# Centring and key sums moved to TensorE, and six weighings to VectorE, in a two-layer retention and mixture-of-experts kernel

## The edit

- The down weights are loaded untransposed and multiplied on the chip by the centring matrix (`centre_down`, nine products in three groups, copied out twice by ScalarE and once by VectorE). The rows of the second layer's result then have mean zero; the `bn_stats`, `bn_aggr` and subtraction of VectorE are replaced by a square with sum on ScalarE (`var_y2`).
- For sequence 0 of block 1 the sum over key dimensions is made by TensorE (`sum_terms`, eight products with the identity after the one between the blocks), in place of two `reduce` of VectorE; its outer products are laid out the other way round.
- Six of the 16 weighings are made by VectorE straight out of the spread's bank (`weigh_dve`), with no copy by ScalarE.
- The token statistics of block 1 go from VectorE to ScalarE; the queries are rotated without decay, so that two of the four tables go, and the epsilon is scaled instead (`head_eps`); logits in two instructions for both sequences, routing in four products instead of six, `turn_comb` as one-pass products.
- The first gate and up products wait for the high parts of the rows alone. The third load is split in two. Nine of 16 calls of `warm` go, and the order of the stages is new on all engines.

```diff
-TABLE_ON_DVE = ((0, 0), (0, 1))
+TABLE_ON_DVE = (0,)
...
+SUM_ON_PE = (0,)
...
+WEIGHED = [(b, n) for b in range(B) for n in range(1, UNITS)]
+IN_BANK = ((0, 3), (0, 6), (1, 2), (1, 4), (1, 6), (1, 8))
...
-    decay = np.stack([1.0 / grow, grow], axis=1)
+    decay = np.stack([1.0 / grow, EPS / grow ** 2], axis=1)
...
-        project.0.1 warm.0 project.1.0 warm.0 sum_kv prefix.0.0.0 project.1.1 project_v.1 prefix.0.0.1 prefix.0.1.0
-        prefix.0.1.1 turn_q centre_wo inter prefix.1.0.0 turn_ret.0.0 prefix.1.0.1 project_out.0.0 prefix.1.1.0 warm.1
-        warm.1 turn_ret.0.1 project_out.0.1 prefix.1.1.1 turn_xm.0.0 warm.1 warm.1 warm.1 warm.1 turn_xm.0.1 warm.1
-        route.0 gate.0.0 up.0.0 turn_ret.1.0 turn_ret.1.1 gate.0.1 up.0.1 gate.0.2 up.0.2 project_out.1.0
...
+        project.0.1 project.1.0 sum_kv prefix.0.0.0 project_v.1 prefix.0.0.1 prefix.0.1.0 prefix.0.1.1 centre_wo
+        project.1.1 centre_down.0 prefix.1.0.0 prefix.1.0.1 turn_ret.0.0 prefix.1.1.0 project_out.0.0 turn_q
+        turn_ret.0.1 prefix.1.1.1 inter project_out.0.1 sum_terms.0 turn_xm.0.0 centre_down.1 turn_xm.0.1
+        centre_down.2 gate.0.0 route.0 turn_ret.1.0 up.0.0 turn_ret.1.1 up.0.1 gate.0.1 gate.0.2 up.0.2
...
-        apply.0.1.1 head_recip.0.0 reduce.0.1.0 scale_heads.0.0 reduce.0.1.1 apply.1.0.0 head_var.0.1 reduce.1.0.0
-        head_recip.0.1 apply.1.0.1 scale_heads.0.1 y_recip.0.0 apply.1.1.0 first_residual.0.0 reduce.1.0.1
-        reduce.1.1.0 y_recip.0.1 ln2_recip.0.0 first_residual.0.1 norm_x1.0.0 apply.1.1.1 ln2_recip.0.1
-        xm_high_dve.0.0 norm_x1.0.1 reduce.1.1.1 xm_high_dve.0.1 xm_low.0.0 xm_low.0.1 head_var.1.0 head_var.1.1
...
+        rotate_sum.0.0 outer_dve.0.0.1 rotate.0.1 mask_kv rotate_sum.0.1 apply.0.0.0 reduce.0.0.0 apply.0.0.1
+        x_recip.1 apply.0.1.0 reduce.0.0.1 apply.0.1.1 head_var.0.0 reduce.0.1.0 head_recip.0.0 reduce.0.1.1
+        scale_heads.0.0 rotate.1.1 head_var.0.1 rotate_sum.1.1 head_recip.0.1 apply.1.0.0 scale_heads.0.1 apply.1.0.1
+        y_recip.0.0 apply.1.1.0 first_residual.0.0 apply.1.1.1 reduce.1.1.0 y_recip.0.1 ln2_recip.0.0
+        first_residual.0.1 norm_x1.0.0 reduce.1.1.1 ln2_recip.0.1 xm_high_dve.0.0 norm_x1.0.1 head_var.1.0 xm_low.0.0
+        head_var.1.1 xm_high_dve.0.1 xm_low.0.1 head_recip.1.0 head_recip.1.1 scale_heads.1.0 scale_heads.1.1 logits.0
+        best.0 score_gap.0 hidden.0.0 best_index.0 one_hot.0 hidden.0.1 hidden.0.2 take_down_dve first_residual.1.0
...
-        outer_pool.1.1.0 gate_low.0 outer_pool.1.1.1 up_low.0 up_low.1 gate_low.1 hot_weights.0 combine.0
...
+        outer_pool.0.1.0 outer_pool.0.1.1 rotate_pool rotate_pool_sum head_eps.1 outer_pool.1.0.0 outer_pool.1.0.1
+        outer_pool.1.1.0 outer_pool.1.1.1 gate_low.0 up_low.0 gate_low.1 up_low.1 hot_weights.0 combine.0
...
+            def sum_terms(r):
+
+                pe.wait_ge(sems["qt_sb"], 1)
+                pe.wait_ge(sems["kvs_done"], 1)
+                pe.wait_ge(sems["const_ident"], 1)
+                pe.wait_ge(*applied(1, r))
+                pe.wait_ge(*applied(1, 1, r))
+                terms = qs[1][:, r, 0:D * DH].rearrange("p (h u v) -> p u h v", u=DH, v=DH)
+                mm(result(1, r), q_t[:, r, :], kv_sum[:, r, :], start=True, stop=False)
+                for u in range(DH):
+                    m = mm(heads(result(1, r)), ident[:, :], terms[:, u, :, :], start=False, stop=(u == DH - 1))
+                m.then_inc(sems["sum_ps"], 1)
...
+            def centre_down(i):
+
+                pe.wait_ge(sems["ld_downs"], 16)
+                pe.wait_ge(sems["const_centre"], 1)
+                if i == 0:
+                    pe.wait_ge(sems["k_sb"], 1)
+                    pe.wait_ge(sems["v_sb"], upto("v_sb", 1))
+                elif i == 1:
+                    pe.wait_ge(sems["wd_act"], 1)
+                else:
+                    pe.wait_ge(*applied(1, R - 1))
+                for j in range(THIRD):
+                    m = mm(bank_w[i][:, tile(j)], d_in[:, tile(i * THIRD + j)], centre[:, :], start=True, stop=True)
+                m.then_inc(sems["wd_ps"], 1)
...
+            def split_product(dst, high, low, b, n):
+                cols = tile(n)
 
                 mm(dst, low[:, cols], xm_hi[b][:, :], start=True, stop=False)
                 mm(dst, high[:, cols], xm_hi[b][:, :], start=False, stop=False)
+                if n == 0:
+                    pe.wait_ge(sems["xmlo_done"], upto("xmlo_done", b))
                 return mm(dst, high[:, cols], xm_lo[b][:, :], start=False, stop=True)
...
             def route(b):
                 pe.wait_ge(sems["xmlo_done"], upto("xmlo_done", b))
                 pe.wait_ge(sems["gate_lo"], 1)
                 for r in range(R):
-                    dst, hi, lo = scores(b, r), xm_hi[b][:, tile(r)], xm_lo[b][:, tile(r)]
-                    mm(dst, hi, w_gate[1][:, 0:E], start=True, stop=False)
-                    mm(dst, hi, w_gate[0][:, 0:E], start=False, stop=False)
-                    m = mm(dst, lo, w_gate[0][:, 0:E], start=False, stop=True)
+                    dst, hi, lo = scores(b)[:, r, :], xm_hi[b][:, tile(r)], xm_lo[b][:, tile(r)]
+                    mm(dst.rearrange("p (k e) -> p k e", e=E), hi, w_gates[:, :, 0:E], start=True, stop=False)
+                    m = mm(dst[:, 0:E], lo, w_gate[0][:, 0:E], start=False, stop=True)
                 m.then_inc(sems["lg_ps"], 1)
 
             def turn_comb(b):
                 pe.wait_ge(sems["clo_done"], upto("clo_done", b))
                 pe.wait_ge(sems["lg_sb"], upto("lg_sb", b))
                 for r in range(R):
-                    m = nc.tensor.transpose(bank_turn[b][0][:, tile(r)], comb_2[b][:, r, :].bitcast(fp32), ident[:, :])
+                    m = mm(bank_turn[b][0][:, tile(r)], comb_2[b][:, r, :], ident_r[:, :], start=True, stop=True)
                 m.then_inc(sems["ct_ps"], 1)
...
             def gate(b, n):
                 m = b * UNITS + n
                 if n == 0:
-                    pe.wait_ge(sems["xmlo_done"], upto("xmlo_done", b))
+                    for r in range(R):
+                        pe.wait_ge(*high_part(b, r))
...
-                    pe.wait_ge(sems["cbc_done"], upto("cbc_done", b, j))
+                    pe.wait_ge(*spread_read(*WEIGHED[b * PAIRS + j - 1]))
...
+            def x_total():
+                act.wait_ge(sems["ld_fourth"], 16)
+                for r in range(R):
+                    i = activate(x_copy[:, r, :], tokens[1][:, tile(r)], Identity, accum_out=x_sum[:, r:r + 1])
+                i.then_inc(sems["x_total"], 1)
...
+            def x_squares():
+                act.wait_ge(sems["x_centre"], 1)
+                for r in range(R):
+                    i = activate(x_dev[:, r, :], tokens[1][:, tile(r)], Square, scale=D ** -0.5, bias=x_off[:, r:r + 1],
+                                 accum_out=x_var1[:, r:r + 1])
+                i.then_inc(sems["x_squares"], 1)
...
 
                 act.wait_ge(sems["inter_ps"], 1)
-                activate(qs[1][:, :, :].rearrange("p r (n u) -> p r n u", u=DH + 1)[:, :, :, DH],
-                         bank_q[:, R * P:].rearrange("p (r n) -> p r n", r=R), Copy).then_inc(sems["inter_sb"], 1)
+                for r in range(R):
+                    if r not in SUM_ON_PE:
+                        i = activate(qs[1][:, r, :].rearrange("p (n u) -> p n u", u=DH + 1)[:, :, DH], bank_q[:, tile(R + r)], Copy)
...
+            def take_down(i):
+                act.wait_ge(sems["wd_ps"], i + 1)
+                activate(w_down[:, i * THIRD * D:(i + 1) * THIRD * D], bank_w[i][:, 0:THIRD * P], Copy).then_inc(sems["wd_act"], 1)
...
+            def var_y2(b, r):
+                for t in range(R):
+                    if t == r or bank_out[b][t] is bank_out[b][r]:
+                        act.wait_ge(sems[f"down_ps{t}"], upto(f"down_ps{t}", b))
+                variance(y2_v[b], r, y2_sq[b], bank_out[b][r][:, tile(r)], root_eps[:, :]).then_inc(sems["y2_var"], 1)
...
-                if b > 0:
+                if b > 0 and (b - 1, j + 1) not in IN_BANK:
                     act.wait_ge(*weight_used(b - 1, j + 1))
                 activate(cbc[j][:, :], bank_c[:, 0:N], Copy).then_inc(sems["cbc_done"], 1)
...
 
             k = heads(qk[b][KEYS][:, r, :])[:, h * HH:(h + 1) * HH, :]
             values_h = heads(values_of)[:, h * HH:(h + 1) * HH, :]
+            at_k, at_v = (3, 2) if keys_outside(b, r) else (2, 3)
             return engine.tensor_tensor(
-                kv[b][r][h][:, :].rearrange("p (h v u) -> p h v u", v=DH, u=DH),
-                k.unsqueeze(2).broadcast_to([P, HH, DH, DH]), values_h.unsqueeze(3).broadcast_to([P, HH, DH, DH]), ALU.mult)
+                kv[b][r][h][:, :].rearrange("p (h x y) -> p h x y", x=DH, y=DH),
+                k.unsqueeze(at_k).broadcast_to([P, HH, DH, DH]), values_h.unsqueeze(at_v).broadcast_to([P, HH, DH, DH]), ALU.mult)
...
                 if b == 0:
                     dve.wait_ge(sems["ld_second"], 16)
```

(75 more changed lines are left out.)

275 lines of the change are left out of this document (151 added, 124 removed).

## What the kernel has to compute

```python
# x: (16, 256, 128); h = 16 heads of dh = 8; _layernorm has no gain and no offset
def _L0_attn_ref(x, WQ, WK, WV, WO, gamma, beta):
    Q, K = xpos_rotate(einsum('bsd,hud->bshu', x, WQ)), xpos_rotate(einsum('bsd,hud->bshu', x, WK))
    V = einsum('bsd,hud->bshu', x, WV)
    QK = einsum('bihd,bjhd->bhij', Q, K)
    scale = 1.0 - 2.0 ** (-5.0 - arange(h))
    QKD = QK * decay_mask(s, scale)[None]          # scale ** (i - j) for j <= i, else 0
    R = einsum('bhij,bjhd->bihd', QKD, V).reshape(b, s, d)
    return group_norm(R, gamma, beta, h) @ WO

def _moe_forward(flat):                            # 16 experts of 64, the best 2, one shared of 128
    logits = flat @ router_w.T
    topk_scores, topk_idx = top_k(logits + router_bias, 2)
    combine = scatter(softmax(topk_scores), topk_idx)
    hidden = silu(einsum('nd,kde->nke', flat, gate_proj)) * einsum('nd,kde->nke', flat, up_proj)
    out = einsum('nk,nkd->nd', combine, einsum('nke,ked->nkd', hidden, down_proj))
    return out + (silu(flat @ sh_gate.T) * (flat @ sh_up.T)) @ sh_down.T

x = x + _layernorm(_L0_attn_ref(_layernorm(x), ...))
x = x + _layernorm(_moe_forward(_layernorm(x)))
```

## Where the time went without the edit

| what | us |
|---|---|
| median of 3 runs | 57.52 (57.17 to 57.86) |
| the profiled execution: its own time | 57.63 |
| its span in the profile, slowest core | 55.9 (all cores 55.2 to 55.9) |
| TensorE busy, share of the span | 47.8, 86% |
| VectorE busy | 37.4, 67% |
| ScalarE busy | 32.4, 58% |
| GpSimd busy | 37.4, 67% |
| chain that ended last: TensorE, VectorE | 52%, 27% of the span |

### Profiler output for the unedited kernel

The page is one execution under the profiler, slowest core; times in us unless marked ns, Lnnn a source line. Parts: engine busy times, 40 slices in busy tenths (PEclk is TensorE's granted clock), DMA queues, the critical chain, the costliest instruction groups (busy, mean ns, idle before and its releaser), DMA issues.

```text
span 55.9 us, 1156 instructions; the slowest of 8 cores (55.2 to 55.9 us)
## 1 busy us (share of the span) xinstructions
PE 47.8 (86%) x318; PEld 40.8 (73%) x318; DVE 37.4 (67%) x129; ACT 32.4 (58%) x104; POOL 37.4 (67%) x64
## 2 busy tenths in 40 slices
PE   1999998999879968487999999999999999999200
PEld 1997887574453543467899998999999999999100
DVE  0350999999999999998945872585113177655940
ACT  0091027239864739946998968759568447490400
POOL 5870937998899999079118599855997779681000
PEclk9999999999999999999999999999999999999996
DMA  0698899930000000000000000000000000000202
GB/s 0 141 278 185 271 243 323 310 125 7 0 0 0 6 0 0 0 18 0 0 0 0 0 0 0 6 12 0 0 0 0 0 0 0 0 0 0 86 13 94
DMA packets 1286, 2.96 MB, mean 53 GB/s; under 512 B 256, under 2 KB 512, under 8 KB 1280
## 3 DMA queue, kind: packets, MB, share of 16 engines
q1 hardware_dynamic: 1152, 2.89, 18.1%
q10 hardware_dynamic: 128, 0.00, 0.1%
HBM read 2.63 MB, written 0.26 MB: 52 GB/s over the span
## 4 chain that ended last, share of the span: by engine, by line
PE 52%; DVE 27%; DMA 8%; issue 5%; DVEq 1%; SPq 1%; ACT 1%; ACTq 0%
DMA second<-in_second 8%; PE state L596 7%; DVE ret_sb L882 4%; PE state L585 4%; DVE qs L868 4%; PE state L528 4%; PE state L529 4%; PE state L530 4%; PE bank_v L596 4%; PE state L471 2%; DVE bank_v L882 2%; PE bank_q L528 2%; PE bank_k L528 2%; PE bank_k L530 2%; PE bank_k L529 2%
## 5 line engine op out<-in xcount | busy, mean ns | idle before, releaser
L758 ACT ACTIVATE cbc<-state 128x256 f32<-128x256 f32 x16 | 6.1, 382 | 4.5 <-PE state L585 4.4
L471 PE MATMUL state<-kv,upto_now 128*128 128x512 f32 x16 | 8.0, 603 | 0.3 <-POOL kv L778 0.3
L778 POOL TENSOR_TENSOR kv<-qk,v 128x512 f32<-128x512 f32 x7 | 7.3, 1065 | 1.4 <-ACT v L657 1.3
L1135 POOL TENSOR_TENSOR part<-sil,cbc 128x256 f32<-128x256 f32 x8 | 5.8, 734 | 1.7 <-ACT cbc L758 1.6
L1135 POOL TENSOR_TENSOR hid<-part,cbc 128x256 f32<-128x256 f32 x8 | 5.7, 732 | 0.4 <-ACT cbc L758 0.2
L596 PE MATMUL state<-w_down,hid 128*128 128x128 f32 x36 | 5.9, 275 | 0.0
L976 DVE TENSOR_TENSOR hid<-state,part 128x256 f32<-128x256 f32 x8 | 3.4, 422 | 3.4 <-POOL part L1135 1.5
L528 PE MATMUL state<-xm_hi,w_up 128*128 128x256 f32 x18 | 5.7, 314 | 0.0
L868 DVE TENSOR_TENSOR qs<-state,qk 128x512 f32<-128x512 f32 x8 | 5.4, 675 | 0.0
L585 PE MATMUL state<-comb_t,sel 128*128 128x256 f32 x16 | 5.3, 333 | 0.0
L420 PE MATMUL state<-zeros 128*128 128x128 f32 x18 | 4.1, 397 | 1.2 <-POOL zeros L1014 1.2
(11 more groups left out here) (191 smaller groups left out, 148.9 us busy)
## 6 DMA issues: line engine op xcount, KB each, us to landing
g_in<-in_gates SPq DMA_DIRECT2D x1, 584.0 KB, 7.6
u_in<-in_ups SPq DMA_DIRECT2D x1, 576.0 KB, 9.2
w_down<-in_downs SPq DMA_DIRECT2D x1, 576.0 KB, 10.1
third<-in_third SPq DMA_DIRECT2D x1, 320.0 KB, 5.4
second<-in_second SPq DMA_DIRECT2D x1, 257.0 KB, 4.4
first<-in_first SPq DMA_DIRECT2D x1, 256.0 KB, 2.7
result<-x SPq DMA_DIRECT2D x2, 128.0 KB, 2.1
early<-in_third ACTq DMA_DIRECT2D x1, 0.2 KB, 2.3
```

What stands on the lines that cost most here:

```text
L471: mm(state[r][:, half(h)], upto_now[:, :], kv[b][r][h][:, :], start=True, stop=True).then_inc(sems["pre_ps"], 1)
L778: return engine.tensor_tensor(kv[b][r][h][:, :].rearrange("p (h v u) -> p h v u", v=DH, u=DH), k.unsqueeze(2).broadcast_to([P, HH, DH, DH] ...
L1135: tt(dst[:, :], other[:, :], cbc[n - 1][:, :], ALU.mult).then_inc(weight_used(b, n)[0], 1)
```

## On the chip

Run time went down by 2.3%.

| what | before | after |
|---|---|---|
| median | 57.55 us | 56.28 us (56.15 to 57.18) |
| ratio | | 0.977, interval 0.974 to 0.980 |
| the profiled execution: its own time | 57.63 us | 56.16 us |
| its span, slowest core (all cores) | 55.9 (55.2 to 55.9) | 54.4 (53.9 to 54.4) |
| busy: TensorE, VectorE, ScalarE, GpSimd | 47.8, 37.4, 32.4, 37.4 us | 48.0, 36.0, 33.0, 31.6 us |

A forecast was written before the change was run, and what follows sets the result against it. VectorE was taken to bound the kernel up to 25.5 us, then TensorE to about 51 us. Earlier start 2.0, fewer products 0.3 and end chain 0.3 made 2.6 us, less 0.4 for waits: 55.3 us, between 54.3 and 56.8.

The forecast's parts named there:

- the waits that it gives back: 0.4 us returned for waits an earlier TensorE will meet: first silu behind its table load, one spread bank freed by two engines.
- head sums: Two head sums moved ahead of the gates, counted as 0.4 us against the earlier start of TensorE.
- Net start: 2.0 us earlier: TensorE's full stretch, from 25.5 us before, was to start 2.0 us earlier, mainly through work taken off VectorE.
- the gates' shorter wait: Before the first gate product: gates wait for the high parts of the rows only, 0.4 us gained.
- The 0.9 us that the prediction put on statistics and one table: VectorE, first layer: loses its tokens' statistics and one table, together about 0.9 us by durations in the trace.
- The 0.3 us for the centring products in front of the gate: TensorE, just before the gate: the last three centring products were to lose about 0.3 us.
- TensorE works without a gap: From 25.5 to about 51 us TensorE was taken as full at full clock, with VectorE and GpSimd having spare time.
- 0.3 us for fewer products: TensorE's full stretch: fewer routing and turning products were to give 0.3 us.
- The weighings should bring almost nothing: Six weighings taken from GpSimd and copies taken from ScalarE were to bring almost nothing themselves during TensorE's full stretch.
- The end chain: Kernel's end: one residual of 0.34 us leaves the chain, variance on ScalarE costs about what statistics did; 0.3 us gained.
- the strongest way to slower: Without dummy products TensorE idles before the gates, clock falls, 4.5 us of products double: 59.4 us; slower by over 1% 0.06.

## Looking back

### Why the prediction was partly right

Forecast was 55.3 us (54.3 to 56.8) and faster; measured was 56.28 us against 57.55, ratio 0.977. Direction and range held, but the gain was 1.3 us where 2.2 was forecast, and much of the way to it was wrong. That the time came within the range owes something to chance: the largest term, an earlier TensorE, hardly came, and an earlier first silu, which the prediction names only among the waits that it gives back, made up for part of it.

**The main cause.** The kernel is faster because ScalarE comes to the second layer earlier. The first silu of the second layer starts 0.89 us earlier (27.14 to 26.25 us, medians over the cores), and the chain behind TensorE's last product is 0.33 us shorter (1.70 to 1.37): 1.2 of the 1.3 us. The test is a run that delays it: with two idle copies in front of the silu table the first silu came 0.65 us later and TensorE ended 0.60 us later, though its first product moved by only 0.05 us. The run delays all that ScalarE does from there on, so it shows ScalarE's list from the first silu to be what TensorE keeps its distance to, and not the one silu by itself. In that run, in the kernels before and after, in the kernel before with only the routing made cheaper and in the kernel after with one ScalarE copy made earlier, TensorE's last product ends 24.3 to 24.4 us after the start of the first silu. That the old and the new order agree in this is a balance and no rule: with the weighings back on GpSimd the distance was 25.95 us, with the centring taken out and the clock held 25.11. The silu waits for the table load of 1.28 us, and that for the last root of the first layer's head variances, which ended at 25.72 us before and at 24.83 after. ScalarE's timeline (start, duration, line) of core 4 shows the row of steps, first in the kernel before:

```profile
25.21 0.51 ACT L698 ACTIVATE gn_s<-gn_v,ln_e 128x16 f32<-128x16 f32 x2 [0.54 <-DVE gn_v L886]
25.74 1.28 ACT L623 ACT_TABLE_LOAD   x1
27.03 0.20 ACT L623 ACTIVATE scrap<-zeros 128x1 f32<-128x1 f32 x1
27.14 0.37 ACT L764 ACTIVATE sil<-bank_q 128x256 f32<-128x256 f32 x1
```

And in the kernel after:

```profile
24.54 0.31 ACT L794 ACTIVATE gn_s<-gn_v 128x16 f32<-128x16 f32 x2
24.86 1.28 ACT L697 ACT_TABLE_LOAD   x1
26.15 0.20 ACT L697 ACTIVATE scrap<-zeros 128x1 f32<-128x1 f32 x1
26.26 0.37 ACT L868 ACTIVATE sil<-bank_q 128x256 f32<-128x256 f32 x1
```

What made that root early is the key sum moved to TensorE, and by the traces the head sums put ahead of the gates. With the two reductions back on VectorE, and products of zeros to hold the clock, the first silu started at 27.57 us, 1.3 us later, and the ratio was 1.015 (the other 0.9 us of that loss came behind the silu, where VectorE's scaling of heads ran into a GpSimd instruction). The root ended 1.19 us after VectorE's last high part before and 0.09 us after it in the new order; no run moved the head sums alone.

**"Net start: 2.0 us earlier" failed.** The step took VectorE's busy time for the length of the first layer, so that work removed would be time removed. The first product came 0.12 us earlier. Of the terms only the gates' shorter wait came as forecast: from the end of the last high part to the first product it took 0.45 us before and 0.12 after. The last high part itself ended 0.21 us later (24.53 and 24.74 us). From VectorE's first token statistics to its last high part it took 19.09 us before and 19.13 after, while VectorE's busy time in it fell from 19.0 to 18.0 us. By the records of one core each, reductions (1.36 us) and statistics (0.54 us) went; a sum over the value weights (0.19 us) moved ahead of the stretch; head sums (0.45 us) and a low part (0.20 us) moved in front of the last high part; 0.95 us of idle time came in four gaps, at places where VectorE waited for ScalarE or TensorE or, once for 0.32 us, for nothing that the profile shows; the rest is single instructions that last slightly longer. The key sum's move did bring 1.3 us in the new order, the other changes and waits took it back. The 0.9 us that the prediction put on statistics and one table is what the statistics alone last (0.88 us by their durations, and 0.54 by their spacing, which is what leaves the list); the table stood ahead of the first statistics, and these did not start earlier without it: at 5.36 us before, at 5.62 after. In the new list the sum over the value weights stands before them, and on most cores it waits until 5.41 us for a TensorE product behind the seven dummy products at the start; no run changed that. The 0.3 us for the centring products in front of the gate was not lost: without them the first product started at the same 24.86 us.

What caused each gap was not settled. The one run on it made a ScalarE copy of 0.74 us earlier: ScalarE then waited for TensorE in its place, so the copy was not in the chain, and the kernel was 0.6 us slower than the kernel after, because GpSimd ran into a VectorE instruction.

**The head sums were put on the wrong side.** They were counted as a cost of 0.4 us ahead of the gates. The root that the silu table waits for needs them.

**"TensorE works without a gap" failed, and with it 0.3 us for fewer products.** The routing made cheaper in the kernel before gave a ratio of 1.0005: 0.44 us of products went and waits filled them. The starts of the products in the kernel before hold 1.33 us of waits where the row is shown as full: a product of 256 columns is recorded for 0.28 us, and the next one can start 0.117 us after its start.

**"The weighings should bring almost nothing" failed.** With them back on GpSimd the new order lost its whole gain (ratio 0.9995, 1.6 us between silu and last product); put on VectorE alone in the old order they cost 2.9 us (1.050). The new order needs them, and the old VectorE list blocks them: the spread's one bank stays taken while that list waits for the down products of block 0. The 0.4 us given back for waits has no counterpart either: the waits inside TensorE's stretch fell from 1.33 to 0.93 us.

**The end chain was right:** 0.3 us forecast, 0.33 measured. On core 4 the two residuals at the end (0.61 us) became one (0.35), and the way to them from TensorE's last product took 1.02 us in place of 1.09. It is not all that the centring is worth: without it, the clock held, the chain was 0.8 us longer in this order and the way from silu to last product another 0.8.

**The clock, the strongest way to slower, did not come true, but it was real.** The granted clock stayed at 1.00 in the kernel after. With the centring products taken out and nothing in their place it fell on seven of the eight cores, on the slowest to 0.50 from 27 to 29 us, after TensorE had been busy for only 0.6 of the 2 us before 25. The eighth core was as idle then, kept 1.00 and ended its last product as early as with fillers. Products of zeros in the same places brought the last product 1.34 us forward and the ratio from 1.021 to 0.999. The 4.5 us that the prediction put on it were too much: the fall cost 1.34 us, and on the slowest core the clock was back at 0.96 from 29 to 31 us. The Trainium skill (TensorE: Matmul & The Clock Gate, What's actually happening) says that the throttled state is the default and activity releases it; these two runs agree.

### What to carry to other kernels

When several engines run fixed lists, find the one start that the rest of the kernel keeps its distance to, and test it by delaying it alone; here it was a silu behind a table load, not the fullest engine. Read a full TensorE row by the spacing of its starts, not by its busy share, and do not add up the parts of a change that comes with a new order: the same part cost 2.9 us in the old list and was needed in the new one. Products that replace dummy ones also hold the clock, so take them out only with fillers in their place if the part itself is to be measured.

### What the runs showed of the hardware

- A VectorE instruction of 0.28 us with both inputs in SBUF took 1.53 us when a GpSimd tensor_tensor of 1.60 us had started 0.21 us before it, and 0.28 us when it had ended 0.12 us before that one began. In the run with the reductions put back and the clock held, the second scaling of heads at the end of the first layer started 0.12 us after a GpSimd tensor_tensor of 1.34 us and took 1.37 us.
- Nine fp32 products of zeros in the places of the centring products made the difference between a granted clock of 1.00 on all cores and of 0.50 on most of them behind the first gates, worth 1.34 us at TensorE's end.
- The silu table's load took 1.28 us and the next instruction started 0.01 us behind it. The Trainium skill (ScalarE: Activation LUTs, What ACT_TABLE_LOAD costs) gives 1283 ns for the load, which agrees, and a drain of about 1380 ns on top, which is not seen here: from the last root's end to the first silu it took 1.42 us in all, and the measurement decides.
